# Routing of a mixture of experts in four pieces by batch, with fixed slots for each expert and tiles gathered by a table

## Chip, cores and metric

The kernel runs on one core of a Trainium2 chip. The metric is the device time of one execution in microseconds (us); lower is better. The engines are called PE (TensorE, matmuls), DVE (VectorE), ACT (ScalarE), POOL (GpSimd) and SP (SyncE, which issues DMAs).

## What is computed

The reference is a decoder layer on x of 4 batches x 512 rows x 256 values: self attention, cross attention, and a block of latent attention and a mixture of eight experts, each followed by a layer norm. The change is in the last part, the experts. Cut to it:

```python
t = rmsnorm(x, g2).reshape(2048, 256)
logits = t @ gate_w                                  # 2048 x 8
top_v, top_i = jax.lax.top_k(logits, 2)              # two experts for each row
gates = softmax(top_v)
hid = silu(einsum('td,edh->teh', t, w1))             # 256 -> 512, by expert
ye = einsum('teh,ehd->ted', hid, w2)                 # 512 -> 256
out = einsum('te,ted->td', combine(gates, top_i), ye)
x = layernorm(x_in + (x + out))
```

## The kernel before

Rows are held as 16 tiles of 128 (NT = 16), four to a batch (TB = 4, NB = 4 batches). Four stages follow one another, each a block of its own with one program for each engine, and semaphores between them: `self_attention`, `cross_attention`, `latent_attention`, `experts`. In a block, every engine runs its instructions in the order in which they are written; `ch.step` makes DVE wait for its own last instruction before it goes on.

`experts` (L1597) computes each row only for its two experts. It has three parts.

The routing. DVE takes the statistics of all 16 tiles (`row_stats`), the reciprocal root in a chain of small steps (`newton_rsqrt`), and writes the scaled rows into `xe[:, 0]` (L1851). PE turns the rows batch by batch (`turn`, L1722), ACT copies them out scaled (`tT`, L1801), PE multiplies them by the gate weights (`logits`, L1731), all into one bank of `p_h`. When the logits of all four batches are there, DVE picks the two largest of each row (L1861 to L1874) into `chosen`, PE counts with two matmuls how many rows ahead chose the same expert (`p_y`, L1744, L1745), and DVE works out of it the place of each row in a list sorted by experts, in which each expert begins at a multiple of 128 (`scan`, `size`, `first`, `place`, `slot_i`, L1882 to L1899). Out of `first` comes the table `expert_i`, which expert each of the N = 39 tiles of slots belongs to.

The scatter. POOL waits for `slots_ready` and for ACT's copies of the rows for the second choice (`copied`), then issues 32 indirect DMAs of 128 rows each (L1704) into the DRAM buffer `rows`. A row carries two more values, where its result goes and its gate weight. Beforehand the latent stage has filled the 39 tiles of `rows` with zeros (L1275), so that slots which no row takes are blank. While POOL scatters, DVE adds x2, the input of the block, to X (L1906).

The tile loop. SP waits for all 32 scatters and loads the 39 tiles of `rows` into a ring of NX = 6 buffers `xt` (L1672), the load of tile i behind the last uses of tile i - 6 (`x_turned`, `dest_ready`, `y_ready`). For each tile PE turns the rows (L1752), multiplies them by the first weights of the tile's expert, which DVE copies into `w1c` (L1919), ACT applies silu, PE multiplies by the second weights (L1776), ACT scales with the gate (`y`, L1826), and POOL scatters the 128 results into the DRAM buffer `routed` (L1709), to the place that DVE has put into `dest` (L1913). The end reads `routed` back, adds and normalises.

Of the kernel before, what the change touches and what calls it, by code (L numbers as in the profile page):

```python
# [7 lines left out]
ALU = mybir.AluOpType  # L8
# [1155 lines left out]
def latent_attention(nc, sems, X, ident, x2_dram, rows_dram, g_dram, w_q, w_dkv, w_uk, w_uv, w_o):  # L1164
    with ExitStack() as ctx:
# [98 lines left out]
        def _(sp):  # L1264
# [9 lines left out]
            for i in range(SLOT_TILES):  # L1274
                sp.dma_start(rows_dram[i * P:(i + 1) * P, :], blank[:, :]).then_inc(m["rows_blank"], 16)  # L1275
            sp.wait_ge(m["rows_blank"], 16 * SLOT_TILES)
# [212 lines left out]
        def _(dve):  # L1489
# [96 lines left out]
ROW = D + 2  # L1586
NX = 6

ME_SEMS = ("dve_steps", "iota_ready", "masks_ready", "xn_ready", "tp_full", "tp_free", "lg_full", "diff_ready",
           "ediff_ready", "scaled", "copied", "chosen", "ranked", "slots_ready", "tiles_ready", "x2_added", "x_turned", "t_ready", "h_full", "silu_ready",  # L1590
# [4 lines left out]
def experts(nc, sems, X, ident, x2_dram, rows_dram, g_dram, gate_w, w1, w2, out):  # L1595
    with ExitStack() as ctx:
# [23 lines left out]
        PAD = NT // 2  # L1620
        scan = [sc.sb(f"scan{i}", [P, PAD + NT, NE]) for i in range(2)]
# [36 lines left out]
        def _(sp):  # L1658
# [7 lines left out]
            sp.wait_ge(m["scattered"], 16 * 2 * NT)  # L1666
            for i in range(N):
                if i >= NX:
                    sp.wait_ge(m["x_turned"], UP + i - NX + 1)
                    sp.wait_ge(m["dest_ready"], UP + i - NX + 1)  # L1670
                    sp.wait_ge(m["y_ready"], UP + i - NX + 1)
                sp.dma_start(xt[:, i % NX, :], rows_dram[i * P:(i + 1) * P, :]).then_inc(rows_loaded[i % NX], 16)  # L1672
# [14 lines left out]
        def _(pool):  # L1687
# [11 lines left out]
            pool.wait_ge(m["iota_ready"], UP + 5)  # L1699
            pool.wait_ge(m["slots_ready"], UP + 1)  # L1700
            pool.wait_ge(m["copied"], UP + NT)
            for t in range(NT):
                for j in range(2):
                    pool.indirect_dma_start(rows_dram[:, :], bass.IndirectOffsetOnAxis(ap=slot_i[:, j, t:t + 1], axis=0),  # L1704
                                            xe[:, j, t, :], None).then_inc(m["scattered"], 16)
            for i in range(N):
# [3 lines left out]
                                        y[:, i % 4, :], None).then_inc(y_scattered[i % 4], 16)  # L1710

        @block.tensor
        def _(pe):
# [11 lines left out]
            def logits(nb):  # L1725

                pe.wait_ge(m["tp_free"], UP + KD * (nb + 1))
                for i in range(TB):
                    t = nb * TB + i
                    for k in range(KD):  # L1730
                        last = nc.tensor.matmul(p_h[:, 0, t * NE:(t + 1) * NE], tT[:, nb % 2, k, i * P:(i + 1) * P], gate[:, k, :],  # L1731
                                                start=(k == 0), stop=(k == KD - 1))
                last.then_inc(m["lg_full"], 1)

            turn(0)
# [5 lines left out]
            pe.wait_ge(m["masks_ready"], UP + 3)  # L1741
            pe.wait_ge(m["chosen"], UP + 1)
            rows = chosen[:, :, :].rearrange("p t e -> p (t e)")
            nc.tensor.matmul(p_y[:, 0, 0:NT * NE], ones[:, :], rows, start=True, stop=True)  # L1744
            nc.tensor.matmul(p_y[:, 1, 0:NT * NE], before[:, :], rows, start=True, stop=True).then_inc(m["ranked"], 1)  # L1745
# [47 lines left out]
        def _(act):  # L1793
            act.wait_ge(m["loaded"], 32)
            act.wait_ge(m["scaled"], UP + 1)
# [6 lines left out]
            for t in range(NT):  # L1802
                nc.scalar.activation(xe[:, 1, t, 0:D], X[:, t, :], ACT.Copy, scale=rstd[:, t:t + 1]).then_inc(m["copied"], 1)
            act.wait_ge(m["diff_ready"], UP + 1)
            nc.scalar.activation(gt[:, 2, :], gt[:, 1, :], ACT.Exp).then_inc(m["ediff_ready"], 1)
# [200 lines left out]
```

## Time and profile before

| | us |
|---|---|
| median of 3 runs (lowest to highest) | 1813.57 (1811.25 to 1818.22) |
| profiled execution, its time | 1817.26 |
| profiled execution, its span | 1815.5 |
| PE busy | 1528.4 (84%) |
| DVE busy | 1136.4 (63%) |
| ACT busy | 834.1 (46%) |
| POOL busy | 261.6 (14%) |

The span runs from the first to the last instruction of the profile; times in the rows count from its start. The stage of the experts starts near 1535 us. Busy shares are means over four stages, so a stage is read by its own windows, and the order of its work by the chain of waits and the timelines of the engines. A line of a timeline that ends in x16 stands for 16 instructions in a row: the start of the first, the time to the end of the last; in the chain of waits "issue" is time in which an engine waited for nothing that the profile shows.

### The profile page before, as it was taken

The numbers are of one execution on the slowest core, as the hardware profiler recorded it, in microseconds if no ns is written. First come the engines' busy times: TensorE is split into PE (matmuls) and PEld (weight loads), VectorE is DVE, ScalarE is ACT, GpSimd is POOL, SyncE is SP. The second block draws the span as 40 slices with busy tenths as digits, with TensorE's granted clock in tenths as the row PEclk, the third lists the DMA queues.
The fourth block names the chain that finished last, engine by engine and source line by source line (L and its number), as shares of the span: only waits on it lengthen the run. The fifth ranks groups of instructions, "written<-read, shape, count | busy, mean of one in ns | idle before, by whom it ended". The sixth has DMA issues, their size and how long they took to land. (4 is left out here: it accounts for less than half of the span.)

```text
span 1815.5 us, 25251 instructions
## 1 busy us (share of the span) xinstructions
PE 1528.4 (84%) x8962; PEld 947.0 (52%) x8962; DVE 1136.4 (63%) x2071; ACT 834.1 (46%) x1447; POOL 261.6 (14%) x233
## 2 busy tenths in 40 slices
PE   3778874999999999999999998957999997419991
PEld 2444443555446544464444654435666664419991
DVE  4454466678775787757867579747878876402214
ACT  1455433454553445535454354404757774204442
POOL 3100000221121211212112121110000000152220
PEclk9899987999999999999999999977989999559996
DMA  3100002000000001000000000025000001522224
GB/s 119 47 1 1 1 1 62 1 13 13 30 19 1 13 13 34 14 2 11 13 13 12 7 8 12 13 73 114 2 1 1 1 1 47 198 99 66 74 65 147
DMA packets 63258, 61.78 MB, mean 34 GB/s; under 512 B 20544, under 2 KB 54336, under 8 KB 62880
## 3 DMA queue, kind: packets, MB, share of 16 engines
q1 hardware_dynamic: 59728, 50.83, 9.5%
q0 software_dynamic: 3408, 9.34, 1.4%
q8 instruction: 74, 1.21, 0.3%
q14 instruction: 48, 0.39, 0.1%
HBM read 41.21 MB, written 18.81 MB: 33 GB/s over the span
## 5 line engine op out<-in xcount | busy, mean ns | idle before, releaser
L1073 DVE TENSOR_SCALAR xa_ex<-xa_ex 128x1024 f32<-128x1024 f32 x256 | 183.2, 716 | 182.7 <-ACT xa_ex L960 181.5
L960 ACT ACTIVATE xa_ex<-xa_p_s 128x1024 f32<-128x1024 f32 x256 | 261.0, 1022 | 45.2 <-PE xa_p_s L818 44.5
L818 PE MATMUL xa_p_s<-xa_qT,xa_kT 64*128 64x512 f32 x1024 | 255.9, 617 | 10.2 <-ACT xa_kT L915 5.7
L829 PE MATMUL xa_p_o<-xa_ex,xa_kv 128*64 128x512 f32 x1024 | 252.0, 610 | 13.7 <-DVE xa_ex L1073 13.7
L1082 DVE TENSOR_TENSOR xa_acc<-xa_acc,xa_ex 128x1024 f32<-128x1024 f32 x192 | 256.1, 1334 | 6.6
L908 ACT ACTIVATE xa_kv<-xa_p_bg 128x512 f32<-128x512 f32 x128 | 77.0, 602 | 231.2 <-PE xa_p_bg L768 231.1
L757 POOL TENSOR_TENSOR xa_kv<-xa_t 128x256 f32<-128x256 f32 x64 | 67.2, 1050 | 724.5 <-DVE xa_t L989 724.5
L829 PEld LDWEIGHTS xa_p_o<-xa_ex,xa_kv 128*64 128x64 f32 x1024 | 61.6, 136 | 187.0 <-issue 149.3
L818 PEld LDWEIGHTS xa_p_s<-xa_qT,xa_kT 64*128 64x128 f32 x1024 | 87.0, 185 | 117.0 <-issue 58.9
L1460 ACT ACTIVATE la_prob<-la_p_s,la_nmx 128x512 f32<-128x512 f32 (+3 forms) x256 | 118.0, 534 | 35.1 <-DVE la_nmx L1557 34.0
L768 PE MATMUL xa_p_bg<-xw_wkv_hi,xa_cT_hi 128*128 128x256 f32 x512 | 113.6, 303 | 7.7 <-ACT xa_cT L902 4.1
L768 PEld LDWEIGHTS xa_p_bg<-xw_wkv_hi,xa_cT_hi 128*128 128x128 f32 x512 | 78.9, 191 | 63.0 <-issue 50.3
L1557 DVE TENSOR_REDUCE la_nmx<-la_p_s 128x2 f32<-128x1024 f32 (+3 forms) x128 | 102.5, 822 | 3.3
L915 ACT ACTIVATE xa_kT<-xa_p_bg 128x512 f32<-128x512 f32 x64 | 38.2, 597 | 142.6 <-PE xa_p_bg L808 142.6
L768 PE MATMUL xa_p_bg<-xw_wkv_lo,xa_cT_hi 128*128 128x256 f32 x512 | 102.7, 281 | 0.0
L768 PE MATMUL xa_p_bg<-xw_wkv_hi,xa_cT_lo 128*128 128x256 f32 x512 | 102.4, 281 | 0.0
L1360 PE MATMUL la_p_f<-ident,la_prob 128*128 128x128 f32 x640 | 97.0, 292 | 1.8 <-issue 1.6
L1919 DVE COPY me_w1c<-me_w1s 128x1024 f32 x39 | 27.1, 696 | 111.7 <-PE me_p_h L1764 111.7
L758 POOL TENSOR_TENSOR xa_kv<-xa_t 128x256 f32<-128x256 f32 x64 | 93.9, 1466 | 0.0
L1360 PEld LDWEIGHTS la_p_f<-ident,la_prob 128*128 128x128 f32 x640 | 72.3, 147 | 38.1 <-issue 31.5
L1764 PEld LDWEIGHTS me_p_h<-me_xT,me_w1c 128*128 128x128 f32 x624 | 77.3, 195 | 4.2 <-ACT me_xT L1812 2.3
L1764 PE MATMUL me_p_h<-me_xT,me_w1c 128*128 128x128 f32 x624 | 77.8, 279 | 1.7 <-ACT me_xT L1812 1.7
(288 smaller groups left out, 2580.1 us busy)
## 6 DMA issues: line engine op xcount, KB each, us to landing
xa_rcp<-xa_inverse_rows SPq DMA_DIRECT2D x62, 128.0 KB, 2.8
rows<-la_blank SPq DMA_DIRECT2D x39, 129.0 KB, 4.4
me_xt<-rows SPq DMA_DIRECT2D x39, 129.0 KB, 2.1
xw_cx<-in_ctx SPq DMA_DIRECT2D x4, 1024.0 KB, 5.4
me_w1s<-in_L_ffn_w SPq DMA_DIRECT2D x8, 512.0 KB, 10.6
me_w2s<-in_L_ffn_w SPq DMA_DIRECT2D x8, 512.0 KB, 10.2
me_w1s<-routed SPq DMA_DIRECT2D x8, 512.0 KB, 7.5
xw_cx<-in_L_xattn_Wkv SPq DMA_DIRECT2D x4, 512.0 KB, 5.3
```

What stands on the lines that cost most here:

```text
L758: nc.gpsimd.tensor_tensor(kr[:, :, :, 32:64], t1[:, :, :, 32:64], t2[:, :, :, 0:32], ALU.add).then_inc(m["kr_ready"], 1)
L768: last = nc.tensor.matmul(out, xx(k), ww(k), start=(n == 0), stop=(n == len(steps) - 1))
L818: last = nc.tensor.matmul(p_s[:, u % 2, j, :], kT[rows, p % 2, c * P:(c + 1) * P], qT[rows, p % 2, :], start=True, stop=True)
L829: last = nc.tensor.matmul(p_o[j * XD:(j + 1) * XD, :], kv[:, p % 2, c, P + j * XD:P + (j + 1) * XD], ex[:, u % 4, j, :], start=(c == 0), s ...
L908: ins = nc.scalar.activation(kv[:, p % 2, 2 * i:2 * i + 2, :], src.rearrange("p (t n) -> p t n", t=2), ACT.Copy)
L960: nc.scalar.activation(ex[:, u % 4, :, :], p_s[:, u % 2, :, :], ACT.Exp, scale=XD ** -0.5).then_inc(m["exp_ready"], 1)
L1073: nc.vector.tensor_scalar(e, e, LO, HI, ALU.max, ALU.min).then_inc(m["clipped"], 1)
L1082: nc.vector.tensor_tensor(acc[:, p % 2, :, :], first, e, ALU.add).then_inc(m["added"], 1)
L1360: last = nc.tensor.transpose(out[:, i * P:(i + 1) * P], src, ident[:, :])
L1460: last = nc.scalar.activation(prob[:, g % 4, hh, c0:c0 + nk], p_s[:, g % 2, hh, c0:c0 + nk], ACT.Exp, bias=nmx[:, g % 4, t, hh:hh + 1])
L1557: last = nc.vector.tensor_reduce(nmx[:, g % 4, t, :], p_s[:, g % 2, :, c0:c0 + (i + 1) * P], AX.X, ALU.max, negate=True)
L1764: last = nc.tensor.matmul(p_h[:, i % 2, c * P:(c + 1) * P], w1c[:, i % 2, k, c * P:(c + 1) * P], xT[:, i % 2, k, :], start=(k == 0), stop= ...
```

## The change

The slots of an expert are no longer placed behind those of the expert before it, which needed the counts of all four batches. Each expert has a fixed region of CAP = 2048 slots, so a row's slot is 2048 times its expert, plus the count of the batches before (`run`), plus its rank in its batch. The routing is thus done batch by batch (`rows`, `pick`, `slots`), and POOL scatters the eight pieces of a batch when its slots are known. `rows` in DRAM grows from 39 to 129 tiles, all of which are filled with zeros in the latent stage. The tiles to be worked on no longer lie one behind the other: `tile_tables` makes a table `place_i` of where each of the 39 tiles begins, and POOL gathers the tiles by it, where SP loaded them. The rest of the tile loop and the end are as before.

```diff
-            for i in range(SLOT_TILES):
+            for i in range(NE * NT + 1):
                 sp.dma_start(rows_dram[i * P:(i + 1) * P, :], blank[:, :]).then_inc(m["rows_blank"], 16)
...
-            sp.wait_ge(m["scattered"], 16 * 2 * NT)
-            for i in range(N):
-                if i >= NX:
-                    sp.wait_ge(m["x_turned"], UP + i - NX + 1)
...
-                sp.dma_start(xt[:, i % NX, :], rows_dram[i * P:(i + 1) * P, :]).then_inc(rows_loaded[i % NX], 16)
...
+            nc.gpsimd.iota(base[:, :], [[CAP, NE]], base=0, channel_multiplier=0, allow_small_or_imprecise_dtypes=True).then_inc(m["iota_ready"], 1)
+            nc.gpsimd.memset(run[:, 0, :], 0.0).then_inc(m["iota_ready"], 1)
...
+            for b in range(NB):
+                pool.wait_ge(m["slots_ready"], UP + b + 1)
+                pool.wait_ge(m["copied"], UP + TB * (b + 1))
+                for t in range(b * TB, (b + 1) * TB):
+                    for j in range(2):
+                        pool.indirect_dma_start(rows_dram[:, :], bass.IndirectOffsetOnAxis(ap=slot_i[:, j, t:t + 1], axis=0),
+                                                xe[:, j, t, :], None).then_inc(m["scattered"], 16)
+            def gather(i):
+                pool.indirect_dma_start(xt[:, i % NX, :], None, rows_dram[:, :], bass.IndirectOffsetOnAxis(ap=place_i[:, i:i + 1], axis=0))\
+                    .then_inc(rows_loaded[i % NX], 16)
+            pool.wait_ge(m["tiles_ready"], UP + 1)
+            pool.wait_ge(m["scattered"], 16 * 2 * NT)
+            for i in range(NX):
+                gather(i)
             for i in range(N):
                 pool.wait_ge(m["y_ready"], UP + i + 1)
                 pool.wait_ge(m["dest_ready"], UP + i + 1)
                 pool.indirect_dma_start(y_dram[:, :], bass.IndirectOffsetOnAxis(ap=dest[:, i % 4, :], axis=0),
                                         y[:, i % 4, :], None).then_inc(y_scattered[i % 4], 16)
+                if i + NX < N:
+                    pool.wait_ge(m["x_turned"], UP + i + 1)
+                    gather(i + NX)
```

PE's order and its new waits, and ACT's:

```diff
             def logits(nb):
                 pe.wait_ge(m["tp_free"], UP + KD * (nb + 1))
+                if nb > 1:
+                    pe.wait_ge(m["chosen"], UP + nb - 1)
...
             turn(0)
+            logits(0)
             for nb in range(NB):
                 if nb + 1 < NB:
                     turn(nb + 1)
-                logits(nb)
+                ranks(nb)
+                if nb + 1 < NB:
+                    logits(nb + 1)
+            pe.wait_ge(m["slots_ready"], UP + NB)
...
-            act.wait_ge(m["scaled"], UP + 1)
             for nb in range(NB):
...
+                act.wait_ge(m["xn_ready"], UP + nb + 1)
+                for t in range(nb * TB, (nb + 1) * TB):
+                    nc.scalar.activation(xe[:, 1, t, 0:D], X[:, t, :], ACT.Copy, scale=rstd[:, t:t + 1]).then_inc(m["copied"], 1)
+                t = slice(nb * TB, (nb + 1) * TB)
+                act.wait_ge(m["diff_ready"], UP + nb + 1)
+                nc.scalar.activation(gt[:, 2, t], gt[:, 1, t], ACT.Exp).then_inc(m["ediff_ready"], 1)
```

`ranks(nb)` holds the two matmuls with `ones` and `before`, now over one batch's `chosen`, for which it waits. DVE's order, in which `rows(b)` has the statistics, the reciprocal root and the scaled rows of a batch, and `pick(b)` its two experts:

```diff
+            def slots(b):
+                t = slice(b * TB, (b + 1) * TB)
+                dve.wait_ge(m["ediff_ready"], UP + b + 1)
...
+                dve.wait_ge(m["ranked"], UP + b + 1)
+                ch.step(nc.vector.tensor_copy(rk[:, :, :, :], p_y[:, b % 2, 0:2 * TB * NE].rearrange("p (n t e) -> p n t e", n=2, e=NE)))
+                for i in range(TB):
+                    n = b * TB + i
+                    nc.vector.tensor_tensor(place[:, n, :], rk[:, 1, i, :], run[:, n, :], ALU.add)
+                    ch.step(nc.vector.tensor_tensor(run[:, n + 1, :], run[:, n, :], rk[:, 0, i, :], ALU.add))
+                ch.step(nc.vector.tensor_tensor(place[:, t, :], place[:, t, :], base[:, :].unsqueeze(1).broadcast_to([P, TB, NE]), ALU.add))
...
+                nc.vector.tensor_copy(slot_i[:, :, t], slot[:, :, t]).then_inc(m["slots_ready"], 1)
...
+            rows(0)
+            dve.wait_ge(m["iota_ready"], UP + 7)
+            for b in range(NB):
+                if b + 1 < NB:
+                    rows(b + 1)
+                pick(b)
+                slots(b)
+            tile_tables()
             dve.wait_ge(m["x2_loaded"], 16)
             dve.wait_ge(m["copied"], UP + NT)
             nc.vector.tensor_tensor(X[:, :, :], X[:, :, :], x2[:, :, :], ALU.add).then_inc(m["x2_added"], 1)
```

`tile_tables` has the steps that made `size`, `first` and `expert_i` before, and eight more for `place_i`, 16 in all.

## Rows read from the trace of the kernel before

**Rows 1.** Windows: stretch, length, busy PE, PEld, DVE, ACT, POOL, clock, DMA, GB/s.

```profile
1600.00:1650.00 50.00, 21.97 (x144) 20.51 (x145) 4.20 (x12) 9.71 (x23) 20.95 (x22) 0.69 0.26 85
1650.00:1700.00 50.00, 50.00 (x347) 47.14 (x346) 10.42 (x28) 21.39 (x55) 12.47 (x13) 1.00 0.24 73
```

**Rows 2.** The chain of waits in the last stage: start us, us, what.

```profile
1568.75 2.27 DVE me_ix L1866 x17
...
1578.87 1.16 POOL rows L1704
...
1580.33 3.97 POOL rows L1704
...
1585.93 0.96 POOL rows L1704
...
1621.34 2.69 DMA rows<-me_xe,me_slot_i
1624.05 2.15 DMA me_xt<-rows
...
1637.43 0.96 POOL routed L1709
...
1641.16 0.96 POOL routed L1709
```

**Rows 3.** The timeline of DVE in the routing: start us, us, operation, count [idle before].

```profile
1535.96 5.33 DVE L116 BATCH_NORM_STATS2 me_st<-X 128x6 f32<-128x256 f32 x16
...
1541.42 1.07 DVE L120 BATCH_NORM_AGGREGATE me_mv<-me_st 128x2 f32<-128x6 f32 x15
1542.52 0.17 DVE L1846 TENSOR_TENSOR me_tmp<-me_mv 128x16 f32<-128x16 f32 x1
...
1545.51 4.03 DVE L1851 TENSOR_SCALAR me_xe<-X,me_rstd 128x256 f32<-128x256 f32 x15
...
1567.53 1.19 DVE L1863 MAX8 me_mx<-me_lg 128x8 f32<-128x8 f32 x16
...
1571.91 0.29 DVE L1874 TENSOR_TENSOR me_chosen<-me_oh 128x128 f32<-128x128 f32 x1
...
1573.58 0.29 DVE L1882 COPY me_scan<-me_p_y 128x128 f32<-128x128 f32 x1 [0.71 <-PE me_p_y L1745]
...
1577.84 0.18 DVE L1899 CAST me_slot_i<-me_slot 128x32 int32<-128x32 f32 x1
...
1579.05 4.42 DVE L1906 TENSOR_TENSOR X<-X,me_x 128x4096 f32<-128x4096 f32 x1
```

**Rows 4.** The timeline of PE: transposes of two batches, logits of one.

```profile
1546.54 3.98 PE L1722 MATMUL me_p_t<-ident,me_xe 128*128 128x128 f32 x16 [12.01 <-DVE me_xe L1851]
1550.31 3.42 PE L1731 MATMUL me_p_h<-me_gate,me_tT 128*128 128x8 f32 x16
```

**Rows 5.** The timeline of ACT: turned copies, rows for the second choice, exponential.

```profile
1547.74 1.46 ACT L1801 ACTIVATE me_tT<-me_p_t,me_g_in 128x512 f32<-128x512 f32 x2 [17.16 <-PE me_p_t L1722]
...
1561.16 6.48 ACT L1803 ACTIVATE me_xe<-X,me_rstd 128x256 f32<-128x256 f32 x16
1571.14 0.21 ACT L1805 ACTIVATE me_gt<-me_gt 128x16 f32<-128x16 f32 x1 [3.50 <-DVE me_gt L1867]
```

**Rows 6.** The timeline of the tile loop: DVE's copy of the weights.

```profile
1642.31 0.69 DVE L1919 COPY me_w1c<-me_w1s 128x1024 f32 x1 [2.97 <-PE me_p_h L1764]
```

**Rows 7.** The timeline of SP in the latent stage: the blank rows.

```profile
1225.96 19.19 SPq L1275 DMA_DIRECT2D rows<-la_blank  x39
```

**Rows 8.** The DMA queues from 1226 to 1248: packets, MB, share of 16 engines.

```profile
q1 hardware_dynamic: 5502, 5.06, 100.7%
q14 instruction: 1, 0.01, 0.2%
```

**Rows 9.** The windows again, behind the loading of the weights.

```profile
1567.00:1574.00 7.00, 1.36 (x5) 1.00 (x5) 5.81 (x61) 0.86 (x3) 0.00 (x0) 0.50 0.01 4
```

**Rows 10.** The groups of instructions from 1775 on: busy us, mean ns.

```profile
L1936 DVE TENSOR_TENSOR X<-X,me_w1s 128x1024 f32<-128x1024 f32 x8 | 9.8, 1225 | 15.8 <-DMA me_w1s<-routed 15.6
```

More of the change, by code:

```diff
@@ L1619, in experts @@
         place = sc.sb("place", [P, NT, NE])
-        PAD = NT // 2
-        scan = [sc.sb(f"scan{i}", [P, PAD + NT, NE]) for i in range(2)]
+        run = sc.sb("run", [P, NT + 1, NE])
+        rk = sc.sb("rk", [P, 2, TB, NE])
+        base = sc.sb("base", [P, NE])
+        begin = sc.sb("begin", [P, N])
+        place_i = sc.sb("place_i", [P, N], I32)
         size = sc.sb("size", [P, NE])
@@ L1844, in _ @@
             xs = [X[:, t, :] for t in range(NT)]
-            row_stats(nc, ch, xs, st, mv, tmp)
-            ch.step(nc.vector.tensor_tensor(tmp[:, :], mv[:, :, 0], mv[:, :, 0], ALU.mult))
-            ch.step(nc.vector.scalar_tensor_tensor(mv[:, :, 1], mv[:, :, 1], 1e-6, tmp[:, :], ALU.add, ALU.add))
-            newton_rsqrt(nc, ch, rstd[:, :], mv[:, :, 1], tmp[:, :], None)
-            nc.vector.memset(tmp[:, 0:1], 0.0).then_inc(m["scaled"], 1)
-            for t in range(NT):
-                last = nc.vector.tensor_scalar(xe[:, 0, t, 0:D], xs[t], rstd[:, t:t + 1], None, ALU.mult)
-                if t % TB == TB - 1:
-                    last.then_inc(m["xn_ready"], 1)
@@ L1893, in _ @@
-            ch.step(nc.vector.tensor_tensor(place[:, :, :], place[:, :, :],
-                                            first[:, :].unsqueeze(1).broadcast_to([P, NT, NE]), ALU.add))
-            for j in range(2):
-                last = nc.vector.tensor_tensor(oh[:, j, :, :], oh[:, j, :, :], place[:, :, :], ALU.mult)
-            ch.step(last)
-            ch.step(nc.vector.tensor_reduce(slot[:, :, :], oh[:, :, :, :], AX.X, ALU.add))
-            nc.vector.tensor_copy(slot_i[:, :, :], slot[:, :, :]).then_inc(m["slots_ready"], 1)
@@ new lines, in pick @@
+            def pick(b):
+                t = slice(b * TB, (b + 1) * TB)
+                dve.wait_ge(m["lg_full"], UP + b + 1)
+                ch.step(nc.vector.tensor_copy(lg[:, t, :], p_h[:, b % 2, 0:TB * NE].rearrange("p (t e) -> p t e", e=NE)))
+                for n in range(b * TB, (b + 1) * TB):
+                    last = nc.vector.max(mx[:, n, :], lg[:, n, :])
+                ch.step(last)
+                for n in range(b * TB, (b + 1) * TB):
+                    last = nc.vector.max_index(ix[:, n, :], mx[:, n, :], lg[:, n, :])
+                nc.vector.tensor_tensor(gt[:, 1, t], mx[:, t, 1], mx[:, t, 0], ALU.subtract).then_inc(m["diff_ready"], 1)
+                ch.step(last)
+                ch.step(nc.vector.tensor_copy(top[:, t, :], ix[:, t, 0:2]))
+                for j in range(2):
+                    last = nc.vector.tensor_tensor(oh[:, j, t, :], num[:, :].unsqueeze(1).broadcast_to([P, TB, NE]),
+                                                   top[:, t, j:j + 1].broadcast_to([P, TB, NE]), ALU.is_equal)
+                ch.step(last)
+                nc.vector.tensor_tensor(chosen[:, t, :], oh[:, 0, t, :], oh[:, 1, t, :], ALU.add).then_inc(m["chosen"], 1)
```

116 lines of the change are left out of this document (52 added, 64 removed).

## The prediction

> **What bounds the kernel now.** I read the windows of the last stage first, to see which engine each stretch belongs to. From 1650 us TensorE is busy for all of every 50 us at full granted clock [rows 1]: there the tile loop is TensorE's own, and nothing that is done to queues shortens it. From 1600 to 1650 TensorE is busy for 22 of 50 us at 0.69 of its clock, and GpSimd for 21: this is the end of the routing. The chain of waits says what is last in it [rows 2]: DVE has the slots at 1578.02 [rows 3], then 32 scatters stand one behind the other on GpSimd (0.96 us each, the second one 3.97; from the fourth at 1585.93 to the last at 1621.34 are 28 intervals of 1.264), the last lands 2.69 us after its start, the first tile of rows comes 2.15 us after that, at 1626.20, and only then does the tile loop begin. So 48.2 us lie between the last slot and the first tile, and DVE, ACT and PE do nothing in them that the end waits for. The scatters need a slot and a row each; both exist early for the first batch, if the routing is cut up. That is the stretch which the change is about.
>
> **The change, part by part.** The sum is made against the profiled execution (span 1815.5, time 1817.26); the median of the runs shown is 3.7 us lower, and the difference found is taken off both.
>
> *DVE's work per batch.* The statistics of 16 tiles take 5.33 and 1.07 us, 13 chained small steps 2.72 (0.21 each, from 1542.52 to the first scaled copy, one copy ahead of the 15 from 1545.51), the scaled copies 0.27 each [rows 3]. For 4 tiles: 1.33 + 0.4 (with two hand-overs) + 1.1, but the 13 steps stay 2.7: I take nothing off for 4 elements in place of 16. So rows(b) is 5.5 us, and the four are 22 us where one pass took 13.6, as the chain of steps is now paid four times. pick(b): copy 0.3, a quarter of the 1.19 for the maxima and of the 2.27 for their indices [rows 2, 3], then cast, one-hot and chosen 0.9: 2.05. slots(b): the wait for the rank matmuls is 1.4 (chosen ends at 1572.20, the ranks are read at 1573.58), with the gate weights inside it; then a copy, four chained pairs at 0.3, base, one-hot, reduce and cast: 2.5. Together 3.9. A batch is 11.45 us.
>
> *When the slots come.* rows(0) ends at 1535.96 + 5.5 = 1541.5, rows(1) at 1547.0. The logits of batch 0: the first transposes of before start at 1546.54 and the second turned copy ends at 1549.20, 2.66 later, and the 16 logit matmuls take 3.42 [rows 4, 5]. That gives 1547.7. Then slots(0) 1553.65, slots(1) 1565.1, slots(2) 1576.55. The last batch has no rows() in front, so its logits are late: ACT turns batch 3 only after the exponential of batch 2 (in-order, behind the new wait on diff_ready), so about 1572.2 + 0.2 + 1.46 + 3.42 [rows 4, 5] and a few hand-overs = 1577.5; pick and slots bring slots(3) to 1583.5. On PE, turn(b+1) and logits(b+1) stand behind or beside ranks(b), which waits for DVE's chosen; with 11 us per batch for about 7 us of PE work this queue holds only the last batch back, and that is in the 1577.5. The slots are thus all known 5.5 us later than before; only the overlap can pay.
>
> *GpSimd's scatters.* Eight scatters are 10.1 us. The first starts 0.85 after its slots, as in before (1578.02 to 1578.87). Batch 0 runs 1554.5 to 1564.6, batch 1 from 1565.95 to 1576.05, batch 2 from 1577.4 to 1587.5, batch 3 directly behind. In before the second scatter took 3.97 instead of 0.96: DVE's add of x2, 4.42 us from 1579.05, lay over it [rows 2, 3]. That add now follows the tile tables (16 steps, some 4.6 us, to about 1588) and falls into batch 3, so 3.0 us are charged again. The last scatter starts at 1587.5 + 7 x 1.264 + 3.0 = 1599.35 and lands at 1602.05.
>
> *The first tiles.* They are now gathered from GpSimd's queue, where SP loaded them. No gather is in the trace. Its issue lies between 0.96 (a scatter, same 128 rows) and 3.97 (the longest indirect DMA seen); I take 0.96, the row of a scatter with nothing beside it. From issue to landing: 2.15 (SP's load) to 2.69 (the last scatter); I take 2.7, plus 0.8 for GpSimd to leave its wait. First tile: 1605.55 against 1626.20, so 20.65 us earlier. The gathers 1 to 5 follow at 1.264 us each, faster than tiles are used.
>
> *DVE against GpSimd.* New is that 24 scatters run beside DVE's small operations; before, only the first two did. The big add delayed one scatter by 3.0 us, and the first, with the start of the add beside it, took 1.16, so 0.2 more [rows 2]. Bounds: nothing (a gain is excluded, undisturbed ones take 0.96 throughout), or all of DVE's two-input chains (about 2.3 us in rows, 2.5 in slots) added for each of batches 0 and 1, less 1.3 us of slack that GpSimd has there, and 4.7 for batches 2 and 3: 11.7. I take 0.15 for each of the 8 that have no slack, 1.2, near the first scatter's row. Gain 19.5.
>
> The Trainium skill, "SBUF — State Buffer", section "Who interferes with whom", says that VectorE and GpSimd share one pair of ports as an exclusive lock, that an operation with two SBUF inputs contends with GpSimd's reads, and that whichever comes first holds the pair for its whole instruction while the other fully blocks. The 3.97 us agree with the half in which DVE is first. Its other half, GpSimd first, would slow the very chain that I let run freely; it is rival B.
>
> *The tile loop.* Between two scatters of the loop GpSimd is free for 2.77 us (3.73 from 1637.43 to 1641.16, less 0.96) [rows 2], and a gather with its 0.30 of issue fits. The weight copy of 0.69 us on DVE starts some 1.15 us after a scatter [rows 6], just where the gather falls; if either waits for the other it costs at most 0.96, and the copied weights are used a whole period of 3.73 later. Gather i+6 stands behind scatter i and its wait for y_ready; SP's load had the same wait, so the lead stays. Cost 0. If that cover were gone, every 0.1 us over it would cost 3 to 4 us.
>
> *The blank rows.* 129 instead of 39 stores on SP, each 0.49 us to issue (19.19 for 39) [rows 7]; their 5.06 MB take 22 us of fully busy DMA engines [rows 8], so 129 end near 1297. No one waits until the stage ends at 1535. Uncovered, the 90 would cost some 50 us. The unknown is instruction loading beside them: one instruction packet fell into the 22 us [rows 8], so two or three fall into the 50 added, and each could come late by a landing of 2.69: 0 to 8 us. I take 0, as instructions are fetched ahead, and leave the upper end to the 2 in 10 outside the range.
>
> *Small things at nothing.* The iota and memset that are added on GpSimd stand at the stage's start, ten us before DVE asks at 1547. The weights: the DMA engines are idle from 1567 [rows 9], so they have landed, and they are needed at 1605; scatters of batch 0 run into that traffic, but nobody waits for their landing. Three more exponentials on ACT are 0.2 each and counted. SP loses its row loads; its last reads of the routed rows keep their waits.
>
> **The rivals.**
> A, the forecast: the routing shrinks by 19.5 us: 1813.6 - 19.5 = 1794. With the bounds above 20.65 to about 9: 1793 to 1804.5.
> B, the lock holds DVE: each scatter stops DVE's next two-input operation for up to 0.96 us. There are 27 such a batch, so all 8 scatters find one: up to 7.7 us a batch, 23 for batches 1 to 3. slots(3) would come at 1606.6, the last scatter at about 1619, the first tile at 1625.5: a gain of 1. At half of each scatter, slots(3) is at 1595 and the gain 12. So 1801 to 1813, middle 1807. Against it: the x2 add began 0.18 us into the first scatter, directly behind the operation before it, and took 4.42 for 4096 elements, where 1024 elements take 1.225 [rows 3, 10]; the slope, 1.04 ns an element, leaves no wait in it.
> C, slower: the gathers make GpSimd the bound of the tile loop. It decides from an issue time of 2.2 us (2.77 less 0.30 of issue and some 0.3 for the wait on y). At 3.97, the longest row, each of 33 gathers is 1.8 us too long, 59 in all, of which the lead of five tiles (18 us) hides a part: +40 against -19.5, so 1834. Against it: the scatters of the loop and 29 of the routing at 0.96 [rows 2], and a loop in which DVE holds nothing longer than 0.69.
> D, the change doesn't do what it says: the pieces do not overlap, because something (DVE's order, the wait for the copies) lets GpSimd start only when all slots are known. 1583.5 + 0.85 + 40.4 + 3 and the gather: first tile at about 1633, +7: 1820. Against it: ACT's copies of a batch (16 in 6.48 us) [rows 5] are done while DVE is in the next rows().
>
> **How the numbers follow.** A 0.82, B 0.10, C 0.06, D 0.02. About 0.5% (9 us) is what a measurement of this kernel can tell from no change. A lies over it but for its tail; B by half. Faster 0.84, same 0.09 (half of B, D, the tail of A), slower 0.07. Forecast 1794. The range takes A's bounds and the first half of B, and below, 6 us for the spread of the runs (1811 to 1818) and a cheaper batch 3: 1788 to 1804.
>
> **What would show it.** Four groups of eight scatters on GpSimd, the first starting near 1554, the last landing near 1602; DVE's cadence of about 11.5 us a batch (15 or more means B); x2's add inside the last group with one scatter of some 4 us; a gather of about 1 us (2.2 or more means C), the first tile near 1605 and y from then on every 3.73 us. In the latent stage the blank stores end near 1297 and TensorE shows no new gaps. Wrong would be: a period over 3.8, scatters that average 1.5 or more beside DVE, or slots(3) after 1590.

## The result, and the profile after

| | before | after |
|---|---|---|
| median, us (lowest to highest) | 1814.59 (1811.25 to 1818.22, 4 runs) | 1792.88 (1792.61 to 1796.01, 4 runs) |
| after : before, 95% interval | | 0.9880 (0.9863 to 0.9896) |
| profiled execution, its time / span | 1817.26 / 1815.5 | 1792.85 / 1791.1 |

The medians lie 21.7 us apart; the forecast was 19.5. The same kernel was timed again on another chip: 1795.96 beside 1815.76, 19.8 us.

First the busy times of the whole span of after (page, its head and part 1).

```profile
span 1791.1 us, 25473 instructions
...
PE 1530.0 (85%) x8974; PEld 946.8 (53%) x8974; DVE 1154.4 (64%) x2198; ACT 835.0 (47%) x1450; POOL 315.0 (18%) x274
```

Nothing got cheaper: TensorE's work is the same (1530.0 us, 1528.4 in before), VectorE has 18 us more, GpSimd 53. All that was gained is waiting. The windows of after, stretch by stretch as in [rows 1]:

```profile
1600.00:1650.00 50.00, 46.09 (x310) 43.22 (x311) 9.29 (x25) 20.25 (x50) 28.70 (x26) 0.93 0.23 67
1650.00:1700.00 50.00, 50.00 (x354) 47.32 (x353) 9.90 (x26) 20.92 (x53) 31.70 (x27) 1.00 0.25 72
```

Where TensorE was busy for 22 of the 50 us from 1600 to 1650, it now is for 46; from 1650 on it is at its limit in both. The chain of waits in after, to be laid beside [rows 2]: start, us, what.

```profile
1550.86 1.16 POOL rows L1704
...
1561.55 0.96 POOL rows L1704
...
1572.78 0.95 POOL rows L1704
...
1584.15 5.06 POOL rows L1704
...
1595.89 2.64 DMA rows<-me_xe,me_slot_i
1598.57 0.75 issue
1599.32 2.75 DMA me_xt<-rows,me_place_i
1602.21 0.67 PE me_p_t L1772 x2
```

The first scatter now starts at 1550.86, where it was 1578.87, and the first tile of rows is turned at 1602.21, where rows came at 1626.20. Of these 24 us, 3.7 do not belong to the change: the stages ahead were shorter by that much in this execution (the blank rows start at 1222.26 here and at 1225.96 in before [rows 7]; 2.6 of the 3.7 lie in cross attention, which no edit touches). Over the profiles of this study the stage of the experts starts anywhere from 1530.6 to 1535.6 us, in two profiles of one kernel at 1531.87 and 1533.78. So from here on times of the last stage are counted from its own start, the first `iota` on GpSimd: 1535.56 in before, 1531.87 in after. The rows for this are the start of the stage, the first turn and the last group of output rows, of before and then of after (whose first turn stands above): start, us, operation.

```profile
1535.56 0.14 POOL L1688 IOTA me_num<- 128x8 f32 x1 [309.63 <-POOLq L1165]
...
1626.33 0.66 PE L1752 MATMUL me_p_t<-ident,me_xt 128*128 128x128 f32 x2 [52.79 <-DMA me_xt<-rows]
...
1806.62 4.04 ACT L1839 ACTIVATE X<-X,me_shift,me_rstd 128x256 f32<-128x256 f32 x8 [7.04 <-DVE me_shift L1939]
```

```profile
1531.87 0.14 POOL L1685 IOTA me_num<- 128x8 f32 x1 [309.64 <-POOLq L1165]
...
1782.21 4.04 ACT L1860 ACTIVATE X<-X,me_shift,me_rstd 128x256 f32<-128x256 f32 x8 [7.04 <-DVE me_shift L1981]
```

So counted, TensorE turns the first tile at 90.77 in before and at 70.34 in after, **20.4 us earlier**, and the last group of output rows starts 20.7 us earlier (271.06, 250.34). What is won at the first tile is kept to the end.

### The profile page after: what moved, and what is told of

Read it like the earlier page. It is cut to its first block and busy times, and to the rows that moved or that the text cites. A ratio compares the mean times of both kernels' runs of the same rounds, so it can differ in the third digit from the quotient of the medians.

```text
span 1791.1 us, 25473 instructions
## 1 busy us (share of the span) xinstructions
PE 1530.0 (85%) x8974; PEld 946.8 (53%) x8974; DVE 1154.4 (64%) x2198; ACT 835.0 (47%) x1450; POOL 315.0 (18%) x274
```

## Experiments

The edits below are to the kernel after where nothing else is said. The ratio is to runs of before on the same chip: e1_hold to e4_add ran on one chip, c_after to e7_sp on a second, e8_warm and e9_warm_sp on a third, c7_sp and c9_warm_sp on a fourth. "First tile" is TensorE's first turn of `xt`, from the stage's start.

| kernel | median us (range, runs) | ratio to before (95%) | first tile |
|---|---|---|---|
| before | see above | 1 | 90.77 |
| after | 1792.88 | 0.9880 | 70.34 |
| e1_hold | 1822.64 (1821.79 to 1823.84, 4) | 1.0043 (1.0029 to 1.0058) | 97.16 |
| e2_gather | 1815.58 (1811.36 to 1824.33, 12) | 1.0012 (0.9997 to 1.0026) | 92.16 |
| e3_blank | 1814.53 (1812.14 to 1817.51, 11) | 0.9992 (0.9980 to 1.0003) | 90.53 |
| e4_add | 1792.69 (1791.07 to 1796.00, 4) | 0.9882 (0.9868 to 0.9897) | 66.55 |
| c_after (after again) | 1795.96 (1795.12 to 1797.26, 4) | 0.9887 (0.9871 to 0.9904) | 69.96 |
| e5_act | 1791.77 (1791.13 to 1793.30, 4) | 0.9863 (0.9846 to 0.9879) | 66.78 |
| e6_three | 1834.63 (1833.32 to 1835.94, 2) | 1.0100 (1.0080 to 1.0120) | 70.43 |
| e7_sp | 1789.08 (1786.72 to 1792.04, 4) | 0.9852 (0.9835 to 0.9868) | 64.95 |
| e8_warm | 1788.24 (1786.27 to 1789.08, 5) | 0.9854 (0.9840 to 0.9867) | 65.43 |
| e9_warm_sp | 1789.70 (1786.21 to 1793.54, 4) | 0.9873 (0.9858 to 0.9888) | 63.73 |
| c7_sp (e7 again) | 1790.47 (1788.35 to 1791.62, 4) | 0.9863 (0.9845 to 0.9881) | 65.06 |
| c9_warm_sp (e9 again) | 1786.47 (1784.08 to 1795.36, 6) | 0.9852 (0.9830 to 0.9874) | 63.87 |

### Is it the overlap? All scatters held until the last slot (e1_hold)

```diff
+            pool.wait_ge(m["slots_ready"], UP + NB)
             for b in range(NB):
                 pool.wait_ge(m["slots_ready"], UP + b + 1)
```

> The changed kernel, but GpSimd waits for the slots of all four batches before its first scatter; nothing else is moved. Theory 1 (the gain is overlap alone): DVE's chain stays at 47.3 us from the stage's start to the last slots, then all 32 scatters follow, 0.85 + 31 x 1.264 + some 4 for the add of x2 + landing and gather (about 6.3): the first tile comes some 97.7 us after the stage's start, against 90.8 in the kernel before and 70.3 in the changed one. So about 1820, 7 us slower than before. Theory 2 (the fixed regions or the split of the work are worth something themselves): clearly less than 1820, at or below 1813. Beside that: with no scatter next to DVE's chain, its casts and copies should all be at their short durations (0.17), if the long ones (0.36) of the changed kernel are GpSimd's doing.

The first tile came at 97.16, 26.8 us later than in after and 6.4 later than in before, and the kernel was 7.6 us slower than before. The pieces alone are a loss; the whole gain is the overlap. It is rival D, forced, at nearly its price (it was put at +7 for the first tile). Start of the stage and first turn in e1_hold:

```profile
1535.41 0.14 POOL L1685 IOTA me_num<- 128x8 f32 x1 [309.68 <-POOLq L1165]
...
1632.57 0.66 PE L1773 MATMUL me_p_t<-ident,me_xt 128*128 128x128 f32 x2 [52.82 <-DMA me_xt<-rows,me_place_i]
```

The same run shows what the scatters do to VectorE, since here it makes its slots with no scatter beside it. The timeline of DVE in e1_hold, then two scatters of POOL in after, then DVE in after: start, us, operation.

```profile
1553.38 0.17 DVE L1916 CAST me_slot_i<-me_slot 128x8 int32<-128x8 f32 x1
...
1560.26 0.17 DVE L1889 CAST me_top<-me_ix 128x8 f32<-128x8 uint32 x1
...
1564.45 0.17 DVE L1916 CAST me_slot_i<-me_slot 128x8 int32<-128x8 f32 x1
```

```profile
1552.32 0.97 POOL L1704 DMA_INDIRECT rows<-me_xe,me_slot_i  x1 [0.30 <-issue]
...
1556.13 0.96 POOL L1704 DMA_INDIRECT rows<-me_xe,me_slot_i  x1 [0.30 <-issue]
```

```profile
1549.83 0.17 DVE L1915 CAST me_slot_i<-me_slot 128x8 int32<-128x8 f32 x1
...
1552.57 0.16 DVE L58 TENSOR_TENSOR me_tmp<-me_rstd 128x4 f32<-128x4 f32 x1
1552.77 0.16 DVE L59 SCALAR_TENSOR_TENSOR me_tmp<-me_tmp,me_mv 128x4 f32<-128x4 f32 x1
...
1556.70 0.36 DVE L1888 CAST me_top<-me_ix 128x8 f32<-128x8 uint32 x1
...
1561.10 0.17 DVE L1915 CAST me_slot_i<-me_slot 128x8 int32<-128x8 f32 x1
...
1583.96 4.42 DVE L1948 TENSOR_TENSOR X<-X,me_x 128x4096 f32<-128x4096 f32 x1
1588.29 1.41 DVE L1961 COPY me_w1c<-me_w1s 128x1024 f32 x2
...
1618.09 0.69 DVE L1961 COPY me_w1c<-me_w1s 128x1024 f32 x1 [2.97 <-PE me_p_h L1784]
```

From slots to slots VectorE takes 11.07 us without scatters and 11.27 with them. The cast at 1556.70 is 0.36 us where it is 0.17 alone (1560.26 in e1_hold): it begins 0.57 us into the scatter of 1556.13 and ends 0.03 us ahead of that scatter's end. The two-input steps at 1552.57 and 1552.77 lie within the scatter of 1552.32 and take 0.16, as they do in e1_hold. So the scatters cost VectorE 0.2 us a batch, where rival B needed 3.9 to 7.7.

### What does the gather cost by itself? (e2_gather, on the kernel before)

SP's row loads in before are replaced by GpSimd's gathers, as in after; the order of the scatters and the slots stay as before.

```diff
+            def gather(i):
+                pool.indirect_dma_start(xt[:, i % NX, :], None, rows_dram[:, :], bass.IndirectOffsetOnAxis(ap=place_i[:, i:i + 1], axis=0))\
+                    .then_inc(rows_loaded[i % NX], 16)
...
+            for i in range(NX):
+                gather(i)
...
+                if i + NX < N:
+                    pool.wait_ge(m["x_turned"], UP + i + 1)
+                    gather(i + NX)
...
+            nc.vector.tensor_copy(place_i[:, :], spare[:, :])
```

> The kernel before, but the 39 tiles are gathered by GpSimd with a table (an ascending one) where SP loaded them. Theory 1: the first tile comes 0.7 (GpSimd leaving its wait) + 2.8 (gather) after the last scatter's landing, where SP's load took 2.15: 1.4 us later, and the loop keeps its 3.73 us a tile, as GpSimd still has about 1 us free in each: 1815 to 1816. Rival C (the gathers bind the loop): a period over 3.73, each 0.1 us of it 3 to 4 us; over 1820.

The first tile was 1.4 us later than in before, and the time the same within its interval (+0.6 us). The loop was untouched: from one scatter of results to the next are 3.73 us in e2_gather as in before. How the gathers fit is read in GpSimd's timeline of after: start, us, operation [idle before].

```profile
1599.32 0.98 POOL L1708 DMA_INDIRECT me_xt<-rows,me_place_i  x1 [2.48 <-DMA rows<-me_xe,me_slot_i]
...
1616.95 1.00 POOL L1718 DMA_INDIRECT routed<-me_y,me_dest  x1 [1.07 <-ACT me_y L1847]
1618.25 1.37 POOL L1708 DMA_INDIRECT me_xt<-rows,me_place_i  x1 [0.30 <-PE me_p_t L1772]
1620.68 1.00 POOL L1718 DMA_INDIRECT routed<-me_y,me_dest  x1 [1.06 <-ACT me_y L1847]
```

A gather is 0.98 us with nothing beside it and 1.37 in the loop: the one at 1618.25 begins under VectorE's copy of the weights (1618.09 to 1618.78, last row of the DVE fence above) and ends 0.84 behind that copy's end. Scatter to scatter is 3.73 us as in [rows 2], and GpSimd still waits 1.06 us of each for `y`.

### Where does rival C begin? (e6_three)

In the loop each gather is followed by two more of the same tile into a buffer that nobody reads.

```diff
                 if i + NX < N:
                     pool.wait_ge(m["x_turned"], UP + i + 1)
                     gather(i + NX)
...
+                for n in range(2 if i >= NX else 0):
...
+                    pool.indirect_dma_start(xd[:, k % 8, :], None, rows_dram[:, :], bass.IndirectOffsetOnAxis(ap=place_i[:, i:i + 1], axis=0))\
+                        .then_inc(idle[k % 8], 16)
```

> The changed kernel, in which each gather inside the tile loop is followed by two more of the same rows into buffers that nobody reads. It prices rival C. Theory 1: GpSimd needs 0.99 + 1.37 + 2 x 0.95 and 4 x 0.30 = 5.5 us a tile and binds: 33 tiles at 5.5 where they took 3.73 for the scatters to end, so 45 us slower than the changed kernel, about 1838, with y every 5.5 us once the lead of tiles is used up. Rival (gathers overlap further than their issue shows): well under 1838.

The first tile stood where it was, and the last output rows came 38.8 us later than in after. GpSimd's timeline in e6_three:

```profile
1703.65 1.00 POOL L1726 DMA_INDIRECT routed<-me_y,me_dest  x1 [0.30 <-issue]
1704.96 0.96 POOL L1710 DMA_INDIRECT me_xt<-rows,me_place_i  x1 [0.30 <-issue]
1706.22 0.94 POOL L1716 DMA_INDIRECT me_xd<-rows,me_place_i  x1 [0.30 <-issue]
1707.47 1.02 POOL L1716 DMA_INDIRECT me_xd<-rows,me_place_i  x1 [0.30 <-issue]
1708.80 1.00 POOL L1726 DMA_INDIRECT routed<-me_y,me_dest  x1 [0.30 <-issue]
```

GpSimd no longer waits for `y`: four DMAs and four issues make a period of 5.15 us, and the loop follows it. Over 33 tiles 1.42 us too much is 47 us; 38.8 were lost, so the tiles loaded ahead hid some 8. The mechanism of rival C is real; what spared the kernel is the size of one gather. The issue time at which it begins, put at 2.2 us, was not tried by itself.

### Do 90 more blank tiles cost? (e3_blank, on the kernel before)

```diff
-            for i in range(SLOT_TILES):
+            for i in range(NE * NT + 1):
```

> The kernel before with 129 blank tiles stored in the latent stage instead of 39; the 90 added ones are never read. Theory 1 (hidden behind the latent stage): no difference within 0.2%, the latent stage as long as before to within 1 us. Rival (the 50 us of busy DMA engines hold up instruction loading): 2 to 8 us longer, with gaps on TensorE between 1245 and 1297.

The ratio of 0.9992 (0.9980 to 1.0003) bounds them between 3.6 us of gain and 0.5 of loss: no cost that shows. In after they stand in SP's queue so, beside [rows 7]:

```profile
1222.26 74.35 SPq L1275 DMA_DIRECT2D rows<-la_blank  x129
```

They end at 1296.6, some 235 us before the stage that needs them.

### The add of x2 out of the scatters (e4_add, e5_act)

In e4_add the add no longer stands ahead of the loop but in it, in four pieces, one every fourth tile from the eighth on.

```diff
-            nc.vector.tensor_tensor(X[:, :, :], X[:, :, :], x2[:, :, :], ALU.add).then_inc(m["x2_added"], 1)
...
+                if i >= 8 and i % 4 == 0 and (i - 8) // 4 < NB:
+                    t = slice((i - 8) // 4 * TB, ((i - 8) // 4 + 1) * TB)
+                    nc.vector.tensor_tensor(X[:, t, :], X[:, t, :], x2[:, t, :], ALU.add).then_inc(m["x2_added"], 1)
```

> The changed kernel, but DVE adds x2 in the tile loop, in four pieces of 1.2 us, each in its wait for the next tile's hidden values. Theory 1 (the add holds a scatter of the last batch, and that is on the path): the first tile comes earlier by the 4.1 us that one scatter was too long, less what the two copies of weights (0.69 each), which now follow the tables at once, hold back: 0.7 to 1.4. So 2.7 to 3.4 us faster than the changed kernel, about 1790, and the period of the loop stays 3.73. Rival (the pieces hold GpSimd's scatter or gather in the loop, or delay the copies of weights): the loop grows by 1 to 5 us and eats the gain.

The scatter of 5.06 us is gone and the first tile 3.8 us earlier. One scatter still stands out, and the two timelines, of POOL and DVE in e4_add, show beside what:

```profile
1586.96 1.43 POOL L1704 DMA_INDIRECT rows<-me_xe,me_slot_i  x1 [0.30 <-issue]
```

```profile
1586.82 1.44 DVE L1958 COPY me_w1c<-me_w1s 128x1024 f32 x2 [1.23 <-issue]
```

It begins 0.14 us behind the first of VectorE's two copies of the weights, of some 0.7 us each. In e5_act, on top of this, ACT makes those two:

```diff
+            act.wait_ge(m["tiles_ready"], UP + 1)
+            act.wait_ge(m["w_loaded"], 16 * 2 * NE)
+            for i in range(2):
+                e = act.value_load(expert_i[0:1, i:i + 1], min_val=0, max_val=NE - 1)
+                nc.scalar.activation(w1c[:, i, :, :], w1s[:, bass.ds(e, 1), :, :].rearrange("p e k n -> p (e k) n"), ACT.Copy).then_inc(m["w_copied"], 1)
```

> The changed kernel, with x2 added in the tile loop (as in e4_add) and the first two copies of weights moved from DVE to ACT, so that DVE issues nothing long while the last batch is scattered. Theory 1 (two-input adds and copies of DVE hold GpSimd's scatters, ACT's copies don't): all scatters of the last batch at 0.96; the first tile 66.1 us after the stage's start, 0.4 earlier than in e4_add. What the loop gets of it hangs on TensorE's clock: 1.7 us less, if the clock rises one tile later, as it did in e4_add. So 1.9 to 4.2 us faster than the changed kernel. Rival (a copy on ACT holds GpSimd as well): a scatter of 1.4 stays.

Now the last group's scatters are 0.96, but the first tile comes at 66.78, no earlier than in e4_add and not at the expected 66.1: the last scatter is only 0.24 us earlier, as another one, ahead of the last group, takes 1.22 here under a step of the tile tables of 0.48 us, and from the last scatter to the first gather are 3.75 us where e4_add has 3.26. The landing of a last scatter varies by as much as this edit is worth. On one chip with after, e5_act is 4.2 us faster (1791.77 and 1795.96, no runs in common); in the two profiles of that chip (e5_act and c_after) the first tile is 3.2 us earlier. e4_add's own median, from another chip, is that of the first runs of after (1792.69 and 1792.88): its 3.8 us are seen in the trace, not in the time. In its profile the last output rows come only 1.9 us earlier in the stage than in after, for the reason that the next run shows, and the stage itself starts 1.5 us later, in stages ahead that the edit does not touch.

### The same kernel again (c_after)

> The changed kernel unchanged, as the yardstick of this row of runs: 1792 to 1796, the first tile 70.3 us after the stage's start.

It gave 1795.96 us, 3 us above the first four runs. In its profile the stage starts 1.9 us later than in the first one of after, and the timeline of PE at the loop's start shows the other half, for after and then for c_after:

```profile
1603.58 3.64 PE L1784 MATMUL me_p_h<-me_xT,me_w1c 128*128 128x128 f32 x16 [0.72 <-ACT me_xT L1833]
...
1608.43 2.05 PE L1784 MATMUL me_p_h<-me_xT,me_w1c 128*128 128x128 f32 x16 [0.99 <-ACT me_xT L1833]
```

```profile
1605.12 3.78 PE L1784 MATMUL me_p_h<-me_xT,me_w1c 128*128 128x128 f32 x16 [0.72 <-ACT me_xT L1833]
...
1610.11 3.78 PE L1784 MATMUL me_p_h<-me_xT,me_w1c 128*128 128x128 f32 x16 [0.78 <-ACT me_xT L1833]
```

When the first tile arrives, TensorE has stood idle for 25 us and has a granted clock of 0.50, the 1.2 GHz level; 16 matmuls take 3.8 us where they take 2.05 at 1.00, the 2.4 GHz level. In after the second tile's matmuls are at the upper level already, in c_after not until the third's: 1.7 us, from one execution of a kernel to another. e2_gather, e4_add, e5_act, e7_sp and c7_sp had it late; before, after, e1_hold, e3_blank and e6_three early.

### The loads back on SP (e7_sp, c7_sp)

On top of e5_act SP reads the table into registers and loads the tiles by plain DMAs; GpSimd has no gathers.

```diff
-            for i in range(NX):
-                gather(i)
...
+            at = [sp.value_load(place_i[0:1, i:i + 1], min_val=0, max_val=NE * CAP) for i in range(NX)]
+            sp.wait_ge(m["scattered"], 16 * 2 * NT)
...
+                sp.dma_start(xt[:, i % NX, :], rows_dram[bass.ds(a, P), :]).then_inc(rows_loaded[i % NX], 16)
```

> e5_act, with the tiles loaded by SP again, from addresses that SP reads out of the table into registers, instead of gathered by GpSimd. Theory 1: the load lands 2.2 us after the last scatter where GpSimd's wait and gather took 3.5: first tile 1.3 to 1.4 us earlier than in e5_act, 64.8 us after the stage's start, period of the loop 3.73. Rival (reading 39 addresses on SP costs more than it saves, or SP's loads fall behind): later first tile or a longer period, up to 1 us a tile.

> The version in which SP loads the tiles from register addresses, once more, beside the one with idle transposes on the same chip. First tile near 65.0 us from the stage's start; hidden(0) 3.79, hidden(1) 2.05 or 3.78 as the clock rises early or late; last output rows near 247 or 245 from the stage's start; time near 1789.

The first tile came at 64.95, then 65.06, 1.8 us earlier than with gathers (e5_act); 0.3 of it are an earlier last scatter, 1.5 the load itself (5.1 us from the start of the last scatter to the first turn, 6.6 in e5_act). GpSimd had its 2.77 us of idle time per tile back. Against after on the same chip it is 6.9 us faster (1789.08 and 1795.96); 5.0 of it are seen in the stage (last output rows at 247.0, c_after 251.9). Against e5_act (1791.77) the runs overlap.

### TensorE kept busy up to the loop (e8_warm, e9_warm_sp, c9_warm_sp)

Transposes of the identity that compute nothing which is used, in e8_warm on top of e5_act, in e9_warm_sp on top of e7_sp.

```diff
+            for _ in range(36):
+                nc.tensor.transpose(p_t[:, 0, 0:P], ident[:, :], ident[:, :])
             pe.wait_ge(m["loaded"], 32)
             def turn(nb):
...
+            for _ in range(120):
+                nc.tensor.transpose(p_t[:, 0, 0:P], ident[:, :], ident[:, :])
             pe.wait_ge(m["tiles_ready"], UP + 1)
```

> The version with the x2 add in the loop and the first two weight copies on ACT, plus transposes of the identity on TensorE that compute nothing the kernel uses: 36 ahead of the first turn of the rows, and 120 behind the last batch's ranks, ahead of the first tile. Theory: in the changed kernel TensorE stands at a granted 0.50 (1.2 GHz) when the first tile of rows arrives, and hidden(0) takes 3.79 us (in some runs hidden(1) too, 3.78) where 2.05 is its time at 1.00. With TensorE kept busy up to the arrival, both take 2.05: the second tile starts 1.7 us earlier (3.4 in runs where hidden(1) is slow too), the first tile itself at the same place, near 66.8 from the stage's start, and the time is near 1788. Rival: the clock does not follow what TensorE did just before (it is granted by something else, or falls again in the wait for the rows), hidden(0) stays at 3.79 and the time at 1791.8; or the idle transposes run past the arrival of the rows, and the first tile is later than 66.8 by as much.

> The same idle transposes added to the version in which SP loads the tiles from addresses that it reads into registers. Theory: first tile where it was, near 65.0 from the stage's start, hidden(0) and hidden(1) 2.05 each in place of 3.79 and 3.78, the time near 1785.7 (1789.1 less 3.4). Rival: as for the version with gathers, hidden(0) stays at 3.79 and the time at 1789; or the first tile comes behind the idle transposes, later than 65.0.

> The version with idle transposes and SP's loads once more, on the chip of its counterpart without them. If the clock is worth what the stage of the first profile shows, hidden(0) and hidden(1) are 2.05 again, the last output rows start near 242 from the stage's start, 3 to 5 us ahead of the counterpart, and the median is lower by as much. If the transposes that stand ahead of the first turn, or anything else about them, give it back elsewhere, the medians are equal, as they were across two chips (1789.70 and 1789.08).

The timeline of PE, of e8_warm and then of e9_warm_sp:

```profile
1579.65 14.83 PE L1803 MATMUL me_p_t<-ident 128*128 128x128 f32 x120 [2.50 <-DVE me_slot_i L1924]
1598.72 0.41 PE L1774 MATMUL me_p_t<-ident,me_xt 128*128 128x128 f32 x2 [4.24 <-DMA me_xt<-rows,me_place_i]
1599.84 3.67 PE L1786 MATMUL me_p_h<-me_xT,me_w1c 128*128 128x128 f32 x16 [0.71 <-ACT me_xT L1837]
...
1604.72 2.05 PE L1786 MATMUL me_p_h<-me_xT,me_w1c 128*128 128x128 f32 x16 [0.98 <-ACT me_xT L1837]
```

```profile
1579.98 14.82 PE L1804 MATMUL me_p_t<-ident 128*128 128x128 f32 x120 [2.57 <-DVE me_slot_i L1925]
1597.30 0.41 PE L1775 MATMUL me_p_t<-ident,me_xt 128*128 128x128 f32 x2 [2.50 <-DMA me_xt<-rows]
1598.42 2.05 PE L1787 MATMUL me_p_h<-me_xT,me_w1c 128*128 128x128 f32 x16 [0.71 <-ACT me_xT L1838]
...
1601.68 2.05 PE L1787 MATMUL me_p_h<-me_xT,me_w1c 128*128 128x128 f32 x16 [0.98 <-ACT me_xT L1838]
```

In e8_warm the idle transposes end 4.24 us ahead of the first tile. Its turn is still at the upper level (0.41 us, as in e9_warm_sp), but the clock is back at the lower one for its matmuls; in e9_warm_sp, with 2.50 us between, it stays up. The windows over the first tile, of e8_warm and then of e9_warm_sp (the clock is third from the end):

```profile
1600.00:1603.00 3.00, 3.00 (x15) 3.00 (x16) 0.00 (x0) 1.09 (x1) 2.39 (x3) 0.50 0.45 123
```

```profile
1597.00:1600.00 3.00, 1.99 (x16) 1.78 (x17) 0.16 (x1) 1.91 (x3) 0.00 (x0) 1.00 0.70 200
```

So e8_warm has half of what was expected for the loop (second tile only), e9_warm_sp all of it; both have the slots of batch 0 about 1 us earlier besides, as the turn of batch 0 takes 1.06 us (e8_warm) and no longer 1.94 (e5_act). In the stage the last output rows start at 245.1 in e8_warm (e5_act: 248.6) and at 242.0 in both profiles of e9 (e7: 247.0 in both). The medians give back less: e9 against e7 on one chip is 1786.47 against 1790.47, but with runs as high as 1795.36, and across two chips it was 1789.70 against 1789.08. In the profiles the stage begins 3 us later with e9 (1533.6, 1533.7) than with e7 (1530.6, 1530.7). Of these, 2.6 lie in the stage of cross attention (from GpSimd's first product to its last 854.5 us in both profiles of e9, 851.9 and 852.0 in those of e7). That last product comes some 370 us before the first idle transpose, so the transposes cannot have delayed it by running, and after and c_after, one and the same kernel, have the two lengths as well (851.9, 854.4). Why it has two lengths is open.

## Why the prediction was right

The steps, those of the prediction taken 3.7 us earlier, as the stage began that much earlier in the profile of after:

| step | predicted | after |
|---|---|---|
| slots(0) known | 1549.95 | 1550.00 |
| a batch, slots to slots | 11.45 | 11.27, 11.23 |
| slots(3) known | 1579.8 | 1579.17 |
| first scatter of batch 3 | 1583.8 | 1582.88 |
| what the x2 add adds to one scatter | 3.0 | 4.1 |
| last scatter starts | 1595.65 | 1595.89 |
| rows of the first tile there | 1601.85 | 1602.07 |
| scatters slowed by small operations | 1.2 in all | 0 |
| loop period | 3.73 | 3.73 |

**VectorE's work** came out within 0.2 us a batch, taken from rows of before and the count of chained steps. The slots are indeed all known later than before (47.3 us into the stage, against 42.5; 4.8 later, where 5.5 were predicted), and the overlap pays for it: e1_hold is that same work with the overlap taken away.

**The scatters** were placed 0.9 us too late before the last batch. 0.35 of it is the cadence; the rest is the 0.85 us between slots and scatter, which was read from before, where GpSimd had waited for long. Behind batch 0 it is 0.28.

**The x2 add** fell into batch 3, as predicted, but cost 4.1 us and not 3.0. The term was mis-sized at its cause: the 3.0 came from the row in which the scatter had begun 1.3 us behind the add's start [rows 2, 3]. Here it began 0.19 us behind it. In both it ended 0.83 us behind the add's end (1583.47 to 1584.30; 1588.38 to 1589.21), and so in e1_hold, where it began 0.62 behind the add and took 4.63. A scatter that begins under such an operation is thus longer by what is left of the operation, less 0.13 us, and where it begins is chance: in c_after it began 0.92 behind the add's start and took 4.33. The bound to charge would have been the whole add, 4.42 less 0.13. e4_add and e5_act take the covers away one by one: 5.06, 1.43, 0.96.

**The contention** charged at 1.2 us was nothing on GpSimd's side in after: but for the first scatter of 1.16 us, the 24 that run ahead of the add are 0.95 to 0.97 (in c_after one of them is 1.22). The gain at the first tile was 20.4, where the sum had 19.45: 1.2 more as this term fell away, 0.9 more from the scatters that started earlier, 1.1 less from the add. That the 20.65 without the contention was hit so closely is luck, as the last two happen to cancel nearly; the mechanism and its order are as predicted. The price came from the first scatter of before, whose 1.16 was put down to the add beginning beside it; but in after the first one is 1.16 with no such add beside it, so that row was misread. What contention there is from small operations falls on VectorE. The Trainium skill, "SBUF — State Buffer", section "Who interferes with whom", lets copies, casts and one-input operations with a scalar contend with GpSimd, besides operations with two inputs, and has the one that issues second blocked for the first one's whole instruction. The trace agrees in part. In after six small casts, copies and one-input steps begin 0.55 to 0.70 us into a scatter; all end 0.03 us ahead of the scatter's end and are 0.05 to 0.21 us longer than in e1_hold. Seven that begin in a scatter's first 0.4 us are not longer, so it is not the whole instruction. Of the 63 two-input steps beside the 25 scatters ahead of the add, on which rival B rested, 56 are as long as in e1_hold to within 0.02 us; two right behind a held copy are 0.15 longer, and five that begin within 0.04 us of a scatter's start 0.03 to 0.07.

**The gathers** were taken at 0.96, between 0.96 and 3.97; they are 0.95 to 0.98 alone and 1.37 beside the weight copy, within the 2.2 that rival C needed. In e6_three the DMAs of a tile no longer fit into the period, and the loop follows them. e2_gather alone shows the whole price of the exchange: 1.4 us at the first tile, with the prediction's 2.7 + 0.8 against SP's 2.15 making 1.35.

**The blank rows** at nothing, by e3_blank: the 0 to 8 us left outside the range did not come.

The profile accounts for 20.7 us in the stage. The other 1 us of the 21.7 between the medians, and the 1.9 us between the two sets of runs of after, are within the spread of the stages ahead. One thing that the prediction had left out is the clock at the loop's start: it is no part of the change, as it varies with one and the same kernel, but its 1.7 us is as large as the smaller terms of the sum.

What beats both kernels: the add in the loop, the first copies on ACT, and SP's loads, with idle transposes or without. Eight runs of the one without have a median of 1789.9, ten of the one with them 1787.5, eight of after 1795.4. e8_warm, with transposes and GpSimd's gathers, is at 1788.24 in five runs. Which of the three is best isn't settled.

## What to carry to other kernels

A serial list of small DMAs on one queue is cut by starting it earlier, not by making it shorter: it pays when the first piece of its input can be had early, even if the last then comes later, and its price is read by adding the pieces' own cost and holding the list back. Move the wide operations that hold such DMAs (here VectorE's add and copies) out of the list's way, to where their engine is idle anyway, and look what follows right behind them. Count the time of a stage from its own start when the stages ahead vary by more than the term in question.

## What the runs showed of the hardware

- TensorE's granted clock rose from 0.50 to 1.00 at the second tile's matmuls in some executions and at the third's in others, in the same kernel (2.05 and 3.78 us for the same 16 matmuls). Ahead of it the engine had been idle for 25 us. With transposes up to 2.50 us ahead of the first tile it stayed at 1.00 (e9_warm_sp); with 4.24 us of idleness it was still 1.00 at the tile's turn and 0.50 for its matmuls (e8_warm).
- An indirect DMA on GpSimd that begins under a wide add or copy of VectorE ends 0.83 or 0.84 us behind that operation's end: the add in before, after and e1_hold, the weight copy in the loop of after. A two-input step of 0.48 us does the same: the second scatter of e1_hold, begun 0.12 us into such a step, took 1.20 us, and one in c_after, e5_act and e8_warm 1.22. One that was under way when the add began wasn't held, nor was the add (e1_hold: scatter 1586.02 to 1586.98, add of 4.42 us from 1586.67).
- Beside scatters of 0.96 us, VectorE's small casts, copies and one-input steps were held only if they began 0.55 to 0.70 us into one, and then to 0.03 us ahead of its end (0.05 to 0.21 us longer, after against e1_hold). Small two-input steps of 0.16 to 0.3 us were longer by 0.07 at most, but for two right behind a held copy (0.15).
- The first indirect DMA of the stage took 1.15 or 1.16 us in before, in after and in e1_hold, with other work beside it in each. It started 0.85 us behind its slots, the later batches 0.28.
- The stage of cross attention, which no edit here touches, took either 852.0 or 854.5 us in most profiles, measured from GpSimd's first product to its last, and both lengths with one kernel (851.9 and 854.4 in after and c_after).
